# A mixture-of-experts stage on one core: the next tile's transposes after the up products, and a new order on ScalarE and VectorE

## The diff under test

Three of the fourth stage's four lists are reordered; no step is added, removed or altered. On TensorE `turnt.{n+1}` moves from between gate and up to behind up, ahead of `downt.{n-1}`. On ScalarE `wht.{n+1}.0` moves ahead of `turnt.{n+1}`. On VectorE `wlt.{n+1}.0` moves ahead of `mult.{n}`, `turnt.{n+1}` moves behind it, and `wlt.{n+1}.1` moves ahead of `flipt.{n}`.

```diff
-        pe4 = "turnt.0 " + words(lambda n: f"gatet.{n} " + (f"turnt.{n + 1} " if n + 1 < NT else "") + f"upt.{n} " + (f"downt.{n - 1} " if n else "") + f"flipt.{n}", NT) + f" downt.{NT - 1}"
-        act4 = "turnt.0 wht.0.0 wht.0.1 " + words(lambda n: f"silut.{n} " + (f"turnt.{n + 1} wht.{n + 1}.0 wht.{n + 1}.1 " if n + 1 < NT else "") + (f"yt.{n - 1}" if n else ""), NT) + f" yt.{NT - 1}"
-        dve4 = "turnt.0 wlt.0.0 wlt.0.1 " + words(lambda n: (f"turnt.{n + 1} " if n + 1 < NT else "") + f"mult.{n} " + (f"wlt.{n + 1}.0 " if n + 1 < NT else "") + f"flipt.{n} " + (f"wlt.{n + 1}.1" if n + 1 < NT else ""), NT)
+        pe4 = "turnt.0 " + words(lambda n: f"gatet.{n} upt.{n} " + (f"turnt.{n + 1} " if n + 1 < NT else "") + (f"downt.{n - 1} " if n else "") + f"flipt.{n}", NT) + f" downt.{NT - 1}"
+        act4 = "turnt.0 wht.0.0 wht.0.1 " + words(lambda n: f"silut.{n} " + (f"wht.{n + 1}.0 turnt.{n + 1} wht.{n + 1}.1 " if n + 1 < NT else "") + (f"yt.{n - 1}" if n else ""), NT) + f" yt.{NT - 1}"
+        dve4 = "turnt.0 wlt.0.0 wlt.0.1 " + words(lambda n: (f"wlt.{n + 1}.0 " if n + 1 < NT else "") + f"mult.{n} " + (f"turnt.{n + 1} wlt.{n + 1}.1 " if n + 1 < NT else "") + f"flipt.{n}", NT)
```

## The program it belongs to

```python
x = x + jnp.tanh(g_xattn[0]) * _L0_xattn_ref(_layernorm(x), ctx_2048, ...)
x = x + jnp.tanh(g_ffn[0]) * _L0_ffn_ref(_layernorm(x), ...)
x = x + jnp.tanh(g_xattn[1]) * _L1_xattn_ref(_layernorm(x), ctx_2048, ctx_2048)
x = x + jnp.tanh(g_ffn[1]) * _L1_ffn_ref(_layernorm(x), ...)

def _L1_ffn_ref(hidden_states, router_w, gate_w, up_w, down_w, ...):
    B, S, H, I, E, TOP_K, NS = (2, 512, 512, 352, 8, 2, 2)
    ...
    topk_w, topk_idx = jax.lax.top_k(probs, TOP_K)
    topk_w = topk_w / jnp.sum(topk_w, axis=-1, keepdims=True)
    combine = combine.at[jnp.arange(T)[:, None], topk_idx].add(topk_w)
    def expert_step(acc, ws):
        gw, uw, dw, ce = ws
        out = jax.nn.silu(x @ gw) * (x @ uw) @ dw
        return (acc + ce[:, None].astype(out.dtype) * out, None)
    moe_out, _ = jax.lax.scan(expert_step, jnp.zeros_like(x), (gate_w, up_w, down_w, combine.T))
    shared = jax.nn.silu(x @ s_gate_w + s_gate_b) * (x @ s_up_w + s_up_b) @ s_down_w + s_down_b
    return (moe_out + shared).reshape(b, s, h)
```

## Baseline

| | |
|---|---|
| measured, median of three | 1167.77 us |
| profiled execution, its own time | 1166.44 us |
| its span | 1164.6 us |
| granted TensorE clock, 850 to 1150 us | 1.00 |
| TensorE busy, 1000 to 1050 us | 47.50 of 50.00 us |
| VectorE busy, 1000 to 1050 us | 32.78 of 50.00 us |
| ScalarE busy, 1000 to 1050 us | 28.98 of 50.00 us |
| fourth stage, TensorE waiting for low parts (matmul line 351) | 20.8 us, 56 times, longest 5.2 us |

### Its profile

One profiled execution on the slowest core, in us unless ns is written; L12 is line 12 of the kernel. 1 busy time (PEld: TensorE's weight loads), 2 busy tenths in 40 slices (PEclk: granted clock), 3 DMA queues, 4 the chain that ended last, 5 costly groups with the idle time before them and its releaser, 6 DMA issues.

```text
span 1164.6 us, 14445 instructions
## 1 busy us (share of the span) xinstructions
PE 1035.3 (89%) x4765; PEld 743.8 (64%) x4765; DVE 654.8 (56%) x1357; ACT 442.1 (38%) x609; POOL 318.9 (27%) x243
## 2 busy tenths in 40 slices
PE   1876899989989999996899999899589999999995
PEld 1533444478878888882576757565367777777773
DVE  3677778734434554443884468222366666666662
ACT  1434433033333443330344332210155555555552
POOL 0000000125535555541020022002124443434432
PEclk9977899999999999999899999899799999999998
DMA  9511003399999999956405121358523333333330
GB/s 321 185 57 61 19 21 111 133 322 268 285 294 263 266 261 275 266 101 188 147 10 108 39 36 11 45 208 297 218 46 63 59 64 67 54 69 69 60 64 9
DMA packets 57097, 158.35 MB, mean 136 GB/s; under 512 B 11795, under 2 KB 12307, under 8 KB 51616
## 3 DMA queue, kind: packets, MB, share of 16 engines
q1 hardware_dynamic: 32000, 90.11, 23.4%
q0 software_dynamic: 21056, 44.66, 20.1%
q10 hardware_dynamic: 3968, 22.66, 5.4%
HBM read 116.20 MB, written 45.80 MB: 139 GB/s over the span
## 4 chain that ended last, share of the span: by engine, by line
PE 56%; DVE 20%; DMA 11%; issue 5%; ACT 4%; DVEq 2%; POOL 2%; ACTq 1%; SPq 0%; POOLq 0%
PE pb L493 10%; DVE parts L956 8%; PE pb L351 8%; PE pb L353 7%; PE pb L352 7%; DMA big<-hn_rows,big 4%; PE pb L636 4%; PE pb L595 4%; PE pb L412 3%; DVE inner L968 2%; PE pb L444 2%; PE pb L358 2%; DVE big L964 2%; DVE big L956 2%; DVEq L1394 2%
## 5 line engine op out<-in xcount | busy, mean ns | idle before, releaser
L493 PE MATMUL pb<-big 128*128 128x192 f32 x1024 | 173.9, 329 | 7.4 <-DVE big L968 5.9
L493 PEld LDWEIGHTS pb<-big 128*128 128x128 f32 x1024 | 169.0, 191 | 13.9 <-issue 11.4
L956 DVE TENSOR_TENSOR parts<-w,parts 128x1408 fp32r<-128x1408 f32 x78 | 127.5, 1635 | 32.2 <-DVE big L956 20.7
L1473 POOL DMA_INDIRECT out<-big x39 | 92.0, 2359 | 174.9 <-ACT big L936 169.4
L351 PE MATMUL pb<-bigr 128*128 128x512 f32 (+2 forms) x320 | 131.0, 409 | 1.5 <-DVE big L960 0.9
L1430 POOL DMA_INDIRECT big<-hn_rows,big x64 | 61.8, 965 | 253.4 <-DVE big L964 226.7
L1446 POOL DMA_INDIRECT acc_rows<-big x64 | 93.9, 1467 | 124.1 <-ACT big L788 110.3
L351 PE MATMUL pb<-parts,turned 128*128 128x352 f32 x312 | 107.7, 345 | 21.3 <-DVE parts L956 20.8
L353 PE MATMUL pb<-bigr 128*128 128x512 f32 (+2 forms) x320 | 126.6, 396 | 0.0
L352 PE MATMUL pb<-bigr 128*128 128x512 f32 (+2 forms) x320 | 126.5, 395 | 0.0
L923 ACT ACTIVATE parts<-w 128x1408 fp32r x78 | 107.9, 1383 | 16.3 <-PE pb L353 10.4
(11 more groups left out here) (145 smaller groups left out, 1485.0 us busy)
## 6 DMA issues: line engine op xcount, KB each, us to landing
big<-in_we SPq DMA_DIRECT2D x32, 1024.0 KB, 8.5
rawr<-in_we SPq DMA_DIRECT2D x32, 512.0 KB, 5.2
w<-in_we ACTq DMA_DIRECT2D x1, 8704.0 KB, 33.0
hn_rows<-big SPq DMA_DIRECT2D x32, 256.0 KB, 2.5
big<-acc_rows SPq DMA_DIRECT2D x32, 256.0 KB, 4.1
acc_rows<-big SPq DMA_DIRECT2D x28, 256.0 KB, 2.7
w<-in_we ACTq DMA_DIRECT2D x1, 6528.0 KB, 27.7
big<-in_x SPq DMA_DIRECT2D x4, 1024.0 KB, 14.8
```

The lines of the kernel that those rows point to most:

```text
L493: r = e.matmul(ps[:, m * CAP:(m + 1) * CAP], WR[b % 4][:, at_:at_ + 128], XT[b % 2][:, k, :], start=(k == 0), stop=(k == 3))
L956: e.tensor_tensor(out_, x, y, op).then_inc(s_dve, c.up())
L1473: e.indirect_dma_start(OUT, bass.IndirectOffsetOnAxis(ap=IDI[:, b:b + 1], axis=0), YS1[b % 3], None, compute_op=ALU.add, bounds_check=2047 ...
```

## Measured

The kernel now needs 2.8% more time.

The changed kernel took 1197.38 us, median of five runs (1196.27 to 1205.93), against 1167.77 us before. The ratio is 1.0275, 95% interval 1.0234 to 1.0317: 29.6 us slower. The executed work is the same (14445 instructions in both); its order is not.

A forecast was written before the change was run, and what follows sets the result against it. The prediction took a serial ring through one tile's gate to the next gate to bound the kernel: its terms summed to 8.60 us, 0.68 above 7.92, over 38 tiles 26 us, so 1194 us, range 1184 to 1204.

The forecast's parts named there:

- the ring: Fourth stage, across engines: gate, silu, high part, low part, multiply, next rows' low part, next gate in series; 8.60 us a tile.
- The sum: Fourth stage: the ring's steps and handovers added up to 8.60 us a tile, 0.68 above 7.92.
- The handover from silu to the high part: On ScalarE, from silu's end to the start of the gate weights' high part: 0.2 us, estimated from idle gaps.
- VectorE's wait between the high part's end and the low part's start: VectorE idle ahead of the gate weights' low part, where the code reads the expert's offset after the wait: 1.04 us.
- The handovers around the multiply: On VectorE, before the multiply and between it and the next rows' low part: 0.2 us each, estimated.
- The way to the other side: Offset read while ScalarE still copies: 1.04 shrinks to about 0.1, the ring to 7.66, time about 1158 us; faster 0.06.
- The bound on what the change could win: TensorE's whole wait for low parts ahead of gate and up, 20.8 us: the most that better order could win.
- TensorE's own work: Fourth stage: about 7.5 us a tile, fitting inside the ring; the inner rows' transposes wait for the multiply there.

## Looking back

### Why the prediction was right

Main cause, shown: the change closed a serial ring on VectorE's list (a series of steps across the engines that starts at one tile's gate products and that the next tile's gate products wait for), and two reads of the expert's offset into a register, one on ScalarE and one on VectorE, which had been nearly hidden, came to stand in that ring. A tile went from 7.92 to 8.77 us; 38 times 0.85 us is 32 us, and the kernel went from 1167.77 to 1197.38 us. Either cure alone more than undid the loss: the gate weights' low part put back behind the rows' low part gave 1159.63 us, and the offsets read one tile earlier, in the new order, gave 1152.8 us.

The parts of the 0.85 us, each from the trace of one of the four combinations of order and reads:

| us a tile | offset read behind the wait | offset read a tile early |
|---|---|---|
| old order | 7.92 | 7.81 |
| new order | 8.77 | 7.56 |

The reads cost 0.11 us in the old order and 1.21 us in the new one: 1.10 us more. The new order by itself saves 0.25 us. The sum is +0.85 us. So neither alone costs much: the ring without the reads runs fastest of all, and the reads outside the ring cost 0.11 us. The measured times agree (reading early saved 2.8 us in the old order and 44.6 us in the new one).

Of the 1.21 us, the gaps in the ring show 0.43 us on ScalarE (silu's end to high part, 0.61 against 0.18) and 0.71 us on VectorE (high part's end to low part, 0.85 against 0.14). ScalarE's share is no fixed price of a read: it arises almost only in tiles whose read started while GpSimd issued a gather of rows, as shown further down.

- **The ring was right, and so was which list closes it.** The prediction said that the next gate's weights' low part, put ahead of the multiply and of the next rows' low part, makes the next gate wait for the whole series gate, silu, high part, low part, multiply, rows' low part. The chain after consists of these pieces and the two reads, and VectorE's new list alone, with the other two engines' lists as before, made the kernel 1208.88 us.
- **The sum was 8.60 us and the ring measured 8.77, in part by luck.** Its terms were off and partly cancelled. The handover from silu to the high part was put at 0.2 us and measured 0.61 on the mean, because ScalarE reads the offset there too; the prediction charged that read on VectorE alone. VectorE's wait between the high part's end and the low part's start was taken from the stage's first tile, 1.04 us, and measured 0.85; the read itself took 0.55 us in that tile and 0.30 at the median. The handovers around the multiply, put at 0.2 each, measured 0.13 and 0.15. Two tiles at a lower clock, which the prediction did not have, add 0.09 us to the mean tile.
- **The way to the other side was a real mechanism that the old code does not use.** The prediction said that with the offset read while ScalarE still copies, the ring would be 7.66 us and the kernel about 1158 us. The code reads it after the wait, so this did not happen; made to happen, on both engines, the ring measured 7.56 us and the kernel 1152.8 us.
- **The bound on what the change could win held.** The prediction bounded it by TensorE's wait of 20.8 us for low parts. The new order without the reads won 14.5 us against the kernel before (1167.28 minus 1152.8). Of this, 0.25 us a tile, 9.5 us over 38, comes from the order; the chain of the old order without the reads holds the inner rows' copy ahead of the up weights' low part, the one of the new order does not. The rest, 5 us, is of the size of what the reads cost in the old order (0.11 us a tile, 4.2 us).
- **TensorE's own work fitted inside, as said.** TensorE sat idle for 29.9 us ahead of the inner rows' transposes, for the multiply, where it had waited 0.7 us.

### What to carry to other kernels

Before moving a step ahead on an in-order engine, follow from one tile's start to the next what each step now waits for, across engines, and add the series up: here no engine was full (in the changed kernel TensorE was busy 263.7 of 300 us), and the reordered lists closed a ring of 8.77 us around work that ran in 7.56 us once the reads were out of it. Look for register reads that stand behind a wait in that ring; done a tile ahead they were nearly free here. An order is worth trying again once such a cost is gone: the order that lost 2.75% with the reads in place won 1.2% without them.

### What the runs showed that was not expected

- A read of the same offset costs very different times by where it stands: VectorE starts its low part 0.85 us after the high part's end when it had stood idle for it, and 0.14 us after the previous step's end when the read could run beside that step. On ScalarE the same list gave 0.61 us from silu to the high part in the changed kernel and 0.19 us with the gate weights' low part moved back. The reads themselves differ. ScalarE's in the changed kernel (ns: least, median, most), with a gather of rows that GpSimd issued 0.37 us before silu and read started:

```profile
L921 ACTq TENSOR_LOAD <-big x39: 273/819/992, 841.7 to 1174.9; - x39
...
1049.84 0.99 POOL L1465 DMA_INDIRECT big<-hn_rows,big  x1 [0.31 <-issue]
```

  And with the gate weights' low part moved back:

```profile
L921 ACTq TENSOR_LOAD <-big x39: 272/275/482, 828.7 to 1125.3; - x39
```

  In the changed kernel 27 of the 38 reads behind the first tile started 0.13 to 0.73 us after the start of such a gather, and each took 0.46 to 0.99 us; of the other 11, ten took 0.27 to 0.28 us and one 0.85. With the low part moved back none started during a gather, and all 38 took 0.27 to 0.29 us. In the kernel before it was VectorE's read: 18 of the 21 that started during a gather took 0.70 us or more, of the 17 others one, but the multiply ran beside the first 0.41 us of it. That the gather lengthens the read is argued from these times; no run moved the gather alone, and by what means it would is open.
- In the profiled execution of the changed kernel two of the 38 steps took 10.24 and 10.67 us, against a median of 8.74. In both TensorE's granted clock had fallen (start and end of the stretch, us; busy us of each engine and instructions, then granted clock, DMA share, GB/s):

```profile
942.00:946.00 4.00, 3.37 (x16) 3.12 (x15) 3.03 (x4) 0.00 (x0) 2.75 (x2) 0.71 0.06 8
...
1083.00:1088.00 5.00, 4.73 (x20) 4.52 (x19) 2.77 (x4) 0.56 (x2) 2.58 (x2) 0.66 0.47 74
```

  In the first, TensorE had stood idle 0.85 us ahead of the inner rows' transposes and 0.63 us ahead of the gate, and the matmuls then went from 0.16 to 0.29 us apart, at the lower of the two levels, for about 3 us. In the second it had stood idle 1.19 us ahead of the inner rows' transposes. Together the two steps are 3.4 us (1.50 plus 1.93) of the 32 longer than the median, so the clock is not the cause of the loss. It fell inside the stage in one more kernel, the other slow one, with VectorE's list alone; in the kernel before and in the three others the granted clock was 1.00 from 850 to 1125 us.
